# Causal mask as constant rows in the stacks plus 64-row triangles

**Trace summary.** One profiled execution on the slowest core, in us unless ns is written; L12 is line 12 of the kernel. 1 busy time (PEld: TensorE's weight loads), 2 busy tenths in 40 slices (PEclk: granted clock), 3 DMA queues, 4 the chain that ended last, 5 costly groups with the idle time before them and its releaser, 6 DMA issues.

```text
span 2730.7 us, 57194 instructions
## 1 busy us (share of the span) xinstructions
PE 2267.1 (83%) x24094; PEld 1196.8 (44%) x24195; DVE 1702.9 (62%) x3805; ACT 1261.3 (46%) x2025; POOL 783.0 (29%) x658
## 2 busy tenths in 40 slices
PE   3568887988889766488899999999999989998964
PEld 1346555665556543223244443443444434433332
DVE  5647566565654544367677676776777767667327
ACT  2323434343342212135565655666656655655623
POOL 2224232323311111523143243351533513202110
PEclk9789999999999978679899999999999999999977
DMA  2101010010100111321122122230321201202053
GB/s 83 47 17 48 32 48 32 32 48 19 45 17 32 48 47 47 106 79 59 64 93 87 48 85 66 68 111 24 102 78 63 80 30 64 70 26 96 27 216 123
DMA packets 127439, 171.33 MB, mean 63 GB/s; under 512 B 8864, under 2 KB 94880, under 8 KB 127184
## 3 DMA queue, kind: packets, MB, share of 16 engines
q1 hardware_dynamic: 123088, 167.15, 18.3%
q10 hardware_dynamic: 4096, 0.53, 0.1%
HBM read 91.11 MB, written 76.02 MB: 61 GB/s over the span
## 4 chain that ended last, share of the span: by engine, by line
PE 64%; DVE 17%; ACT 7%; issue 4%; DMA 3%; ACTq 3%; SPq 2%; POOL 1%; DVEq 0%; POOLq 0%
PE general L885 10%; PE general L562 9%; PE out_of_heads L763 9%; PE scores L704 6%; PE scores L680 4%; PE general L896 4%; PE general L548 4%; DVE maxima L1399 3%; PE turned_scores L718 3%; ACTq L1104 3%; PE general L528 3%; PE out_of_heads L636 2%; DMA k_stacks<-k_stack 2%; PE out_of_heads L646 2%; PE scores L594 2%
## 5 line engine op out<-in xcount | busy, mean ns | idle before, releaser
L1399 DVE TENSOR_REDUCE maxima<-scores 128x1 f32<-128x512 f32 (+3 forms) x1536 | 798.0, 553 | 392.5 <-PE scores L680 241.7
L1083 ACT ACTIVATE probs_turned<-turned_scores 128x512 f32<-128x512 f32 x1152 | 682.8, 600 | 531.5 <-PE turned_scores L680 282.8
L704 PE MATMUL scores<-k_stacks,q_stacks 51*128 51x512 bf16 (+3 forms) x1536 | 455.0, 341 | 74.5 <-DVE maxima L1399 47.9
L718 PE MATMUL turned_scores<-q_stacks,k_stacks 53*128 53x512 bf16 (+3 forms) x1536 | 446.2, 334 | 39.7 <-ACT probs_turned L1083 39.6
L704 PEld LDWEIGHTS scores<-k_stacks,q_stacks 51*128 51x128 bf16 x1536 | 125.7, 95 | 325.3 <-DVE maxima L1399 196.1
L680 PE MATMUL scores<-mask_scores,identity 64*128 64x256 bf16 (+3 forms) x954 | 250.8, 263 | 0.0
L680 PE MATMUL turned_scores<-mask_turned,identity 64*128 64x128 bf16 (+3 forms) x969 | 249.8, 258 | 0.0
L1704 POOL TENSOR_TENSOR ln_low<-ln 128x512 bf16<-128x512 f32 x128 | 138.5, 1089 | 283.1 <-DVE ln L1381 283.1
L1683 POOL TENSOR_SCALAR ln<-x_for_attention,ln_mean_var,ln_rstd 128x256 f32<-128x256 f32 x104 | 128.2, 1243 | 209.1 <-DVEq L1478 119.3
L1621 POOL TENSOR_TENSOR state_low<-state_doubled,state_high 128x2048 bf16<-128x2048 f32 x14 | 57.0, 4072 | 380.6 <-ACT state_high L1016 380.6
L680 PEld LDWEIGHTS scores<-mask_scores,identity 64*128 64x128 bf16 (+1 forms) x954 | 90.5, 95 | 165.9 <-issue 85.5
(11 more groups left out here) (231 smaller groups left out, 5171.5 us busy)
## 6 DMA issues: line engine op xcount, KB each, us to landing
x_after_attention<-x_residual SPq DMA_DIRECT2D x16, 1024.0 KB, 5.2
x_times_wo<-x_wo_out SPq DMA_DIRECT2D x64, 256.0 KB, 2.2
k_stacks<-k_stack SPq DMA_DIRECT2D x64, 212.0 KB
q_stacks<-q_stack SPq DMA_DIRECT2D x64, 204.0 KB
x_for_attention<-in_x SPq DMA_DIRECT2D x8, 1024.0 KB, 5.3
x_residual<-in_x SPq DMA_DIRECT2D x8, 1024.0 KB, 5.3
x_for_attention<-x_after_attention SPq DMA_DIRECT2D x8, 1024.0 KB, 12.1
ffn_h<-x_times_wo SPq DMA_DIRECT2D x32, 256.0 KB, 6.9
```

Source lines behind the costliest of these rows:

```text
L704: mx = pe.matmul(bank_s[:, first * P:(first + tiles) * P], QS[at:at + QROWS, r, i * P:(i + 1) * P], KS[at:at + QROWS, r, k0 * P:(k0 + tile ...
L718: ex = pe.matmul(bank_t[:, first * P:(first + tiles) * P], KS[at:at + KROWS, r, j * P:(j + 1) * P], QS[at:at + KROWS, r, i0 * P:(i0 + tile ...
L1083: nc.scalar.activation(PR[:, s % SLOTS, :], TB[s % 2][:, :], ACT.Exp).then_inc(sem["ex_taken"], 1)
L1399: r = dve.tensor_reduce(MP[:, gg % 2, g, at:at + 1], max_bank[m][:, first * P:(first + tiles) * P], AX.X, ALU.max)
```

**Old kernel.**

| what | value |
|---|---|
| median of 3 runs | 2725.35 us (2724.8 to 2729.17) |
| the profiled execution's own time | 2732.81 us |
| its span | 2730.7 us |
| TensorE matmul busy | 2267.1 us (83%), 24094 instructions |
| VectorE busy | 1702.9 us (62%) |
| ScalarE busy | 1261.3 us (46%) |
| GpSimd busy | 783.0 us (29%) |
| mean granted TensorE clock | 0.923 |
| k_stacks, q_stacks loads | 64 of 212.0 KB, 64 of 204.0 KB |

**Computes.**

```python
q = (x @ Wq + bq).reshape(Bb, Ss, H, HD)
k = (x @ Wk + bk).reshape(Bb, Ss, H, HD)
v = (x @ Wv + bv).reshape(Bb, Ss, H, HD)
scores = jnp.einsum('bthd,bshd->bhts', q, k) / jnp.sqrt(jnp.asarray(HD, x.dtype))
alibi = _alibi_bias(Ss, Ss, x.dtype)
causal = jnp.triu(jnp.ones((Ss, Ss), bool), 1)
scores = scores + alibi[None]
scores = jnp.where(causal[None, None], -jnp.inf, scores)
attn = jax.nn.softmax(scores, axis=-1)
out = jnp.einsum('bhts,bshd->bthd', attn, v).reshape(Bb, Ss, Dd)
```

**Change tried.** A diagonal block of 128 x 128 is seen as four quadrants of 64 x 64. The quadrant that is masked as a whole comes from 8 constant rows in the stacks: in row t the queries hold 1 in the first half of tile t, the keys -1e30 in the second half. The two triangles that are left are added by matmuls of 64 rows and 64 columns for each block, in the row tile in which the scores of that head run, one right after the other, without the semaphore between halves. For the second one there is an identity with its halves swapped. The stacks in DRAM have 64 rows for each head, all of them loaded. The constant rows are made once by VectorE and stored by four DMAs.

```diff
@@ -20,8 +20,9 @@
 HV = HD + 1
 SLOT = 64
 ROWS = 3 * HD
-QROWS = ROWS + 3
-KROWS = ROWS + 5
+MASK_ROWS = ROWS + 3
+QROWS = MASK_ROWS + NT
+KROWS = QROWS + 2
 PAIRS = H // 2
 GH = 8
 SLOTS = 12
...
@@ -159,8 +160,8 @@
                 sem[f"{name}{phase}"] = ctx.enter_context(nc.semaphore(f"{name}{phase}"))
 
 
-        q_dram = nc.dram_tensor("q_stack", (2, H, KROWS, T), BF16, kind="Internal").ap()
-        k_dram = nc.dram_tensor("k_stack", (2, H, KROWS, T), BF16, kind="Internal").ap()
+        q_dram = nc.dram_tensor("q_stack", (2, H, SLOT, T), BF16, kind="Internal").ap()
+        k_dram = nc.dram_tensor("k_stack", (2, H, SLOT, T), BF16, kind="Internal").ap()
         x1_dram = nc.dram_tensor("x_after_attention", (B, T, D), F32, kind="Internal").ap()
         x2_dram = nc.dram_tensor("x_after_ffn", (B, T, D), F32, kind="Internal").ap()
         xw_dram = nc.dram_tensor("x_times_wo", (B, T, D), F32, kind="Internal").ap()
...
@@ -383,9 +389,9 @@
                         sp.wait_ge(sem[f"pk_sent{n}"], 48 * (bb + 1))
                 at, h0 = 2 * (gg % 3), HEADS * (gg % GROUPS)
                 for g in range(2):
-                    for stack, dram, n in ((QS, q_dram, QROWS), (KS, k_dram, KROWS)):
-                        sp.dma_start(stack[SLOT * g:SLOT * g + n, at:at + 2, :],
-                                     dram[bb % 2, h0 + g:h0 + HEADS:2, 0:n, :].rearrange("h r t -> r h t")
+                    for stack, dram in ((QS, q_dram), (KS, k_dram)):
+                        sp.dma_start(stack[SLOT * g:SLOT * (g + 1), at:at + 2, :],
+                                     dram[bb % 2, h0 + g:h0 + HEADS:2, :, :].rearrange("h r t -> r h t")
                                      ).then_inc(sem[f"pk_in{gg % 3}"], 16)
 
             for b in range(-2, B + 1):
...
@@ -395,6 +401,10 @@
                     for r in (2, 3):
                         sp.wait_ge(sem["w_split"], r + 1)
                         load_weights(8, r, WS[r % 2], 2 + r % 2)
+                    sp.wait_ge(sem["mask_rows"], 1)
+                    for par in range(2):
+                        for n, dram in enumerate((q_dram, k_dram)):
+                            sp.dma_start(dram[par, :, MASK_ROWS:QROWS, :], HM[:, n, :]).then_inc(sem["mask_stored"], 16)
                 if batch_in(b - 1):
                     store_residual(1, b - 1)
                 if batch_in(b):
...
@@ -667,17 +678,18 @@
                 if j == 14 and chunk_in(n):
                     chunk_turned(n)
 
-            def masked(bank, pieces, mask, at_end, rows_=slice(0, P), stop=True):
+            def triangles(bank, pieces, mask, at_end, at, n):
+
                 blocks = [first + tiles - 1 if at_end else first
                           for i, k0, tiles, first in pieces if (k0 + tiles == i + 1 if at_end else i == k0)]
-                if len(blocks) == 2:
-                    step = blocks[1] - blocks[0]
-                    pe_out = bank[:, :].rearrange("p (a b) -> p a b", b=P)[:, blocks[0]:blocks[1] + 1:step, :]
-                    m = mask[rows_, :].rearrange("p (a b) -> p a b", a=1).broadcast_to([rows_.stop - rows_.start, 2, P])
-                else:
-                    pe_out = bank[:, blocks[0] * P:(blocks[0] + 1) * P]
-                    m = mask[rows_, :]
-                return pe.matmul(pe_out, ident[rows_, :], m, start=False, stop=stop)
+                rows_ = slice(at, at + HALF_ROWS)
+                eye = (ident, ident_x)[(n + at // HALF_ROWS) % 2][rows_, :]
+                columns = bank[:, :].rearrange("p (a b) -> p a b", b=HALF_ROWS)
+                first, last = 2 * blocks[0] + n, 2 * blocks[-1] + n
+                step = max(last - first, 1)
+                m = mask[rows_, rows_].rearrange("p (a b) -> p a b", a=1).broadcast_to(
+                    [HALF_ROWS, len(blocks), HALF_ROWS])
+                return pe.matmul(columns[:, first:last + 1:step, :], eye, m, start=False, stop=(n == 1))
 
             def has_mask(pieces, at_end):
                 return any(k0 + tiles == i + 1 if at_end else i == k0 for i, k0, tiles, first in pieces)
...
@@ -716,29 +728,14 @@
                     mask_ex = has_mask(EXP_UNITS[ue], False)
                     for n, (j, i0, tiles, first) in enumerate(EXP_UNITS[ue]):
                         ex = pe.matmul(bank_t[:, first * P:(first + tiles) * P],
-                                       KS[at:at + KROWS, r, j * P:(j + 1) * P],
-                                       QS[at:at + KROWS, r, i0 * P:(i0 + tiles) * P],
+                                       KS[at_t:at_t + KROWS, r, j * P:(j + 1) * P],
+                                       QS[at_t:at_t + KROWS, r, i0 * P:(i0 + tiles) * P],
                                        start=(n == 0), stop=not mask_ex)
-                halves = [slice(HALF_ROWS * n, HALF_ROWS * (n + 1)) for n in range(2)]
-                if (mask_max or mask_ex) and len(post) and 0 <= s < STEPS:
-                    own_row, other = s % 2, 1 - s % 2
+                for n in range(2):
                     if mask_max:
-                        masked(bank_s, MAX_UNITS[u], mask_s, True, halves[other], False).then_inc(sem["half_masked"], 1)
+                        mx = triangles(bank_s, MAX_UNITS[u], mask_s, True, at_s, n)
                     if mask_ex:
-                        masked(bank_t, EXP_UNITS[ue], mask_t, False, halves[own_row], False
-                               ).then_inc(sem["half_masked"], 1)
-                    fill_slot(s, b, k, post[0])
-                    post = post[1:]
-                    pe.wait_ge(sem["half_masked"], w.next("half_masked", int(mask_max) + int(mask_ex)))
-                    if mask_max:
-                        mx = masked(bank_s, MAX_UNITS[u], mask_s, True, halves[own_row])
-                    if mask_ex:
-                        ex = masked(bank_t, EXP_UNITS[ue], mask_t, False, halves[other])
-                else:
-                    if mask_max:
-                        mx = masked(bank_s, MAX_UNITS[u], mask_s, True)
-                    if mask_ex:
-                        ex = masked(bank_t, EXP_UNITS[ue], mask_t, False)
+                        ex = triangles(bank_t, EXP_UNITS[ue], mask_t, False, at_t, n)
                 if mx is not None:
                     mx.then_inc(sem["mx_full"], 1)
                 if ex is not None:
...
@@ -1330,6 +1330,16 @@
                 step(dve.tensor_copy(CP[0][:, :, :], CS[:, :, :]))
                 dve.tensor_tensor(CP[1][:, :, :], CS[:, :, :], CP[0][:, :, :], ALU.subtract
                                   ).then_inc(sem["state_split"], 1)
+
+            def set_mask_rows():
+
+                dve.memset(HM, 0.0)
+                step(dve.tensor_reduce(tile_of_row[:, :], ident32[:, :].rearrange("p (h t) -> p t h", t=NT),
+                                       AX.X, ALU.add))
+                own_tile = tile_of_row[:, :].rearrange("p (t a) -> p t a", a=1).broadcast_to([P, NT, HALF_ROWS])
+                at = [HM[:, n, :].rearrange("p (t a b) -> p t a b", a=2, b=HALF_ROWS)[:, :, n, :] for n in range(2)]
+                dve.tensor_copy(at[0], own_tile)
+                dve.tensor_scalar(at[1], own_tile, NEG, None, ALU.mult).then_inc(sem["mask_rows"], 1)
 
             def general_in():
                 dve.wait_ge(sem["g_dve"], w.next("g_dve"))
...
@@ -1543,6 +1553,7 @@
                 if b == -1 and k == 80:
                     split_weights(8, 4, [WS[r % 2] for r in range(4)], 2)
                     set_state()
+                    set_mask_rows()
 
             for s in STAGES:
                 b, k = s // BATCH, s % BATCH
```

More of the change, by code:

```diff
@@ L141, in mixer_kernel @@
         for name in (
-            "const_in", "const_ready", "const_stored", "w_in0", "w_in1", "w_in2", "w_in3", "w_split",
+            "const_in", "const_ready", "const_stored", "mask_rows", "mask_stored", "w_in0", "w_in1", "w_in2", "w_in3", "w_split",
             "g_act", "g_dve", "xt_act", "xt_dve", "xw_out", "xw_stored0", "xw_stored1",
@@ L148, in mixer_kernel @@
             "pk_low", "pk_sent0", "pk_sent1", "pk_sent2", "pk_sent3", "pk_in0", "pk_in1", "pk_in2",
-            "half_done", "half_masked", "mx_full", "mx_taken", "mx_ready", "mx_parts", "mx_turned", "mx_row", "mx_sent0", "mx_sent1",
+            "half_done", "mx_full", "mx_taken", "mx_ready", "mx_parts", "mx_turned", "mx_row", "mx_sent0", "mx_sent1",
             "ex_full", "ex_taken", "probs_used", "ot_ready", "ot_turned",
@@ L201, in mixer_kernel @@
         ident = sb("identity", [P, P], BF16)
+        ident_x = sb("identity_halves_swapped", [P, P], BF16)
         ident32 = sb("identity_fp32", [P, P], F32)
+        tile_of_row = sb("tile_of_mask_row", [P, NT], F32)
         mask_t = sb("mask_turned", [P, P], BF16)
@@ L233, in mixer_kernel @@
         U = XI[:, :, :].rearrange("p a b -> p (a b)")
+        HM = flat(OL[:, :, :]).rearrange("p (s t) -> p s t", s=2)
         def halves_of(t):
@@ L351, in _ @@
```

(24 more changed lines are left out.)

**After the run.** Change in run time: -3.0%.

The changed kernel takes 2646.45 us (median of 4 runs, 2642.05 to 2651.77) beside 2727.26 us before on the same chip: ratio 0.9703, 95% interval 0.9676 to 0.9731. That is 81 us less; the forecast was 2685 us with a range down to 2658. The profiled execution took 2651.77 us itself.

The account below looks back on a forecast made before the run. TensorE was taken to set the pace in the second phase's softmax attention (busy 373 of 400 us). Savings of 20, 16 and 13 us, about 49 us, less 9 us for setup, loads and waits, gave 2685 us, range 2658 to 2713.

Parts of the forecast that it names:

- stacks a fifth larger to load: Loading the stacks: a cost against the change, within the 9 us taken off for setup, loads and new waits.
- TensorE's waits from 1500 to 2300 us: Second phase's softmax attention: TensorE's waits for the maxima came to 18.6 us in 800, so TensorE sets the pace.
- the prediction's 16 us for these steps: Masked steps using all 128 rows: some 55 us of masks become 39 us of narrow pairs side by side.
- A floor under the narrow matmuls: Mask matmuls going from 128 to 64 columns: weight load expected to keep each at about 0.06 us, so no gain.
- 376 wide halves: Scores' stream: 376 mask matmuls 256 wide become 128 wide, saving 53 ns each, 20 us.
- two terms for width, 20 and 16 us: Mask columns on TensorE: 20 us from halving 256-wide split masks, 16 us from narrow pairs replacing 128-row masks.
- The semaphore: Handshake between mask halves: second half starts 0.26 us after the fill matmul, 0.213 needed; saving 314 x 0.04 = 13 us.
- 9 us for setup, loads and new waits together: Deduction from the gain: a few microseconds of setup, larger stack loads, and a part turning into waits for VectorE and ScalarE.
- the waits for VectorE to ease: TensorE's stream: scores complete one fill matmul earlier, easing waits for VectorE; no size given.
- 49 were forecast: TensorE's stream in the second phase: columns and handshake together save about 49 us before deductions.
- The feared slower end: Each narrow mask matmul costs its own uncovered weight load, about 0.1 us; with later stacks, 2745 us; chance of slower 0.08.

**Why the prediction was wrong.**

The forecast was faster, 2685 us, a gain of 40 us; measured were 81 us, 2646.45 against 2727.26 us. The direction and the place in TensorE's stream were right, the size was half. The main cause of the gain is the cheaper masks, 58 us net, in which TensorE's busy time fell by 97.5 us; the other 23 us are faster loads of the stacks.

**The step that failed most: the loads were put down as a cost.** The prediction counted "stacks a fifth larger to load" against the change. In truth whole loads of 64 rows are a gain of 23 us: with them alone and the old masks the kernel took 2706.15 against 2729.02 us. Without this gain the changed kernel would have ended near 2669 us, within the range of 2658 to 2713. Before, 51 and 53 rows were loaded. The scores of the first two groups of heads of the second phase waited 14.2 and 8.0 us for them, and the first could start 24.5 us after the first load was issued; with 64 rows everything was there within 9.3 us and nothing waited. It is not the number of bytes. The changed kernel loading 62 of the 64 rows took 2664.78 us with waits of 22.9 us for the stacks, and loading only the 59 and 61 rows in use 3136.79 us, with waits of 437.7 us. What counts is into how many equal shares the rows divide: of the 16 DMA engines one was busy with 59 and 61 rows (share 0.07), two with 62 (0.13), nearly all with 64 (0.96). The wait was in the profile before, 23.3 us in four waits of the scores for the stacks, and was passed over: the prediction took TensorE's waits from 1500 to 2300 us, and these stood at the start of the phase, where no other work covers them. The Trainium skill, "DMA: Bandwidth & Descriptors", section "Why a DMA increments its semaphore by 16 and not by 1", has 127 partitions going through 1 engine and 128 through 16. By that rule 51 rows give 3 and 53 rows 1, and the measured 24.5, 40.6 and 22.5 us for a group of 51 and 53, 59 and 61, and 62 rows agree.

**A price of changing between 128-row and 64-row matmuls, put at nothing.** Where no filling came between the halves of a mask, the kernel before ran a 128-row mask for the scores and then one for the turned scores. The changed one runs both side by side as 64-row matmuls. The two halves of one mask, beside those of the other, stream as many columns as two whole masks one after the other, so by columns this alone is worth nothing, and the prediction's 16 us for these steps came from the narrower masks only. With the masks at their full width again and the semaphore between the halves put back, the changed kernel took 0.9835 of the time before, with the old masks and whole loads 0.9917: 22 us, uncertain by some 12. The trace adds the reason that the prediction lacked: a 128-row mask starts 0.14 us after 64-row scores of 128 columns and 0.32 us after 512, where a 64-row mask starts after 0.06 and 0.22. That is 0.08 to 0.10 us more for the same columns, which makes an estimate of 26 to 33 us in the 326 recorded steps of this kind, before waits. The Trainium skill, "TensorEngine Tiling (Array Packing)", section "Key Properties", states that changing the tiling mode drains TensorE; the 0.14 us agree. That this is the whole surplus was argued, not isolated.

**A floor under the narrow matmuls that is not there.** The prediction took 0.06 us as the least that a mask matmul costs, from 128-column ones that took 0.06 us to the next start. But 0.06 us was simply their 128 columns at 2.4 GHz (53 ns); the 64-column ones of the changed kernel start 0.03 us apart. So the singles were sized at nothing and the pairs in steps without filling at 60 ns where 30 and 53 were due. The Trainium skill, "TensorE: Matmul & The Clock Gate", section "Wait — 56ns, not 53.3ns?", puts the least distance from start to start at about 25 ns; the 30 ns here stay above it. The prediction's 376 wide halves were also those of the scores alone, though the mask of the turned scores beside them is wide in other steps too. Doubling the widths again (each mask 128 columns a block, all else as changed) cost 29 us in time, 2675.28 against 2646.45, and 34 us of TensorE's busy time. The prediction's two terms for width, 20 and 16 us, make 36. So the floor was wrong, but what it left out did not reach the end: waits, and it may be a lower clock, took it back.

**The semaphore** between the halves of a mask was sized at 13 us. Putting it back, with the masks at full width, cost 6 us between the ratios to the kernel before, with an uncertainty of some 13 us: not contradicted and not shown. In the trace the second half then starts 0.25 us after a fill matmul of 512 columns, where the next matmul otherwise follows after 0.22.

**Waits that take back.** The prediction took off 9 us for setup, loads and new waits together, and expected the waits for VectorE to ease. TensorE's busy time in the stream of steps fell by 97.5 us, where 49 were forecast, and the stream by 58, so 40 us turned into waits, most for VectorE's maxima and ScalarE's exponentials (44.7 to 68.5 and 39.6 to 56.0 us). That term was too small, but the gross term it is set against was too small by more.

Step by step from the kernel before, whole loads gave 23 us, running the masks side by side 22, leaving out the semaphore 6, halving the width 30. These four add up to the 81 us because each is taken from the run before it; the sum is no check of them. A check of the first is the 62-row load: the new masks with the old wait back (22.9 us) took 0.9771 of the time before, 18 us above the changed kernel, with an uncertainty of some 11. The main cause of the miss is the 23 us of the loads, entered with the wrong sign; the masks gave the other 58 us net where 49 gross were forecast. The feared slower end (each narrow matmul held by the load of its own weights, 2745 us) did not occur: the weight loads went on beside the matmuls, and the pairs start every 0.03 us.

**What to carry to other kernels.**

Look at the row count of every partial load: a few rows more or less can change a transfer several times over, and a padded, slightly larger load may be the faster one. A wait for a DMA that is short in total but stands at the start of a phase can be worth its full length: here 23.3 us of waits and a gain of 23 us. When small matmuls run between row-tiled ones, keep them in the same tiling, and count their cost from start to start at their own columns.

**What the runs showed of the hardware.**

- The loads of a group of four heads (four DMAs, each with the rows of two heads, 2 KB a row) took 24.5 us with 51 and 53 rows, 40.6 us with 59 and 61, 22.5 us with 62, and at most 9.3 us with 64. In the slow cases the later issues held SyncE's queue for up to 10 us each, where 64 rows took 0.6 to 1.2 us, so that stores and loads behind them came late too.
- While only these loads ran, one of the 16 DMA engines was busy with 59 and 61 rows (share 0.07, 26 GB/s), two with 62 (0.13, 51 GB/s) and nearly all with 64 (0.96, 222 GB/s).
- A 128-row matmul after 64-row ones starts 0.08 to 0.10 us later than a 64-row one does (0.14 against 0.06 us after 128 columns, 0.32 against 0.22 after 512).
- 64-row matmuls of 64 columns, each with weights of its own, start every 0.03 us at full clock, two row tiles at a time.
- The granted clock of the stream of steps was 0.98 with wide masks and 0.96 with narrow ones, in one profiled execution of each. TensorE's idle time (126.7 and 139.9 us) does not order it: the kernel before was idle for 100.3 us and was granted 0.97. Over the whole span the timed runs were granted 0.927 to 0.935 and 0.920 to 0.927.
